# Self attention: seven tiles a block summed by transfers, merged on VectorE, and values two tiles behind the scores

**Profile.** How to read it: one execution, slowest core, us unless ns; L and a number is a source line. 1 busy time by engine, 2 the same in 40 slices (tenths; PEclk the granted TensorE clock), 3 DMA queues, 4 the chain that set the end, 5 groups by cost and what they waited for, 6 DMA issues and landing times. The chain is left out here.

```text
span 3458.4 us, 61046 instructions
## 1 busy us (share of the span) xinstructions
PE 3079.4 (89%) x25919; PEld 1415.9 (41%) x25919; DVE 2646.2 (77%) x2609; ACT 2450.7 (71%) x3030; POOL 206.1 (6%) x291
## 2 busy tenths in 40 slices
PE   4889999996978999998778999999598999999678
PEld 3744333333744333333664333333484433333254
DVE  4657899898456999988574899899665788999823
ACT  3319999995416999996533999998541899999520
POOL 1000000000000000000000000000000000000000
PEclk9999999997998999999799999999698899999879
DMA  0003454452001444544000444454100244444389
GB/s 28 1 1 74 102 113 103 100 110 73 2 0 37 102 102 106 111 96 109 14 1 1 98 105 102 102 109 97 62 1 1 61 102 102 105 102 105 86 286 361
DMA packets 61424, 291.56 MB, mean 84 GB/s; under 512 B 14976, under 2 KB 15392, under 8 KB 34000
## 3 DMA queue, kind: packets, MB, share of 16 engines
q0 software_dynamic: 32000, 218.12, 27.9%
q1 hardware_dynamic: 27984, 60.97, 5.2%
q10 hardware_dynamic: 1152, 8.39, 0.6%
HBM read 64.69 MB, written 21.43 MB: 25 GB/s over the span
## 5 line engine op out<-in xcount | busy, mean ns | idle before, releaser
L1290 DVE TENSOR_TENSOR S<-S,ring 128x2048 f32<-128x2048 f32 x768 | 1760.2, 2292 | 143.9 <-ACT ring L1270 75.2
L1270 ACT ACTIVATE ring<-ps 128x1536 f32<-128x1536 f32 x1024 | 1486.2, 1451 | 0.0
L1187 PE MATMUL ps<-ring,V 128*32 128x512 f32 x8192 | 1083.5, 606 | 1.1 <-ACT ring L1270 1.1
L1264 ACT ACTIVATE ring<-ps 128x512 f32<-128x512 f32 x1024 | 614.5, 600 | 55.5 <-PE ps L1176 32.6
L1176 PEld LDWEIGHTS ps<-qhi,khi 32*128 32x128 f32 x4096 | 197.1, 182 | 913.3 <-ACT ring L1264 851.3
L1176 PE MATMUL ps<-qhi,khi 32*128 32x512 f32 x4096 | 521.6, 498 | 49.8 <-ACT ring L1264 42.1
L1176 PE MATMUL ps<-qlo,khi 32*128 32x512 f32 x4096 | 416.8, 394 | 0.0
L1176 PE MATMUL ps<-qhi,klo 32*128 32x512 f32 x4096 | 415.0, 394 | 0.0
L1187 PEld LDWEIGHTS ps<-ring,V 128*32 128x32 f32 x8192 | 167.7, 108 | 393.8 <-issue 365.2
L853 PE MATMUL ps<-C,XT 128*128 128x512 f32 x512 | 220.8, 593 | 5.8 <-DVE C L768 5.8
L1161 POOL DMA_DIRECT2D M<-ring x160 | 135.1, 844 | 1464.1 <-ACT ring L1270 1428.4
(11 more groups left out here) (252 smaller groups left out, 2520.9 us busy)
## 6 DMA issues: line engine op xcount, KB each, us to landing
M<-ring POOLq DMA_DIRECT2D x192, 1024.0 KB, 7.0
W<-in_L_ffn_weight_dram POOLq DMA_DIRECT2D x16, 1024.0 KB, 10.4
W<-in_L_ffn_weight_dram SPq DMA_DIRECT2D x16, 1024.0 KB, 15.2
X<-in_x_dram SPq DMA_DIRECT2D x20, 512.0 KB, 5.1
t_scratch<-X SPq DMA_DIRECT2D x4, 2048.0 KB, 6.3
inverse_over_qlo<-zi_scratch SPq DMA_DIRECT2D x112, 64.0 KB, 2.0
tin<-t_scratch SPq DMA_DIRECT2D x3, 2048.0 KB, 12.3
out_dram<-tin ACTq DMA_DIRECT2D x6, 1024.0 KB, 6.0
```

The source lines that it names most:

```text
L1187: last = nc.tensor.matmul(ps[h * D:(h + 1) * D, 7, :], V[:, kt, h * D:(h + 1) * D], PR[:, t % PBUFS, h * BANK:(h + 1) * BANK], start=(kt = ...
L1264: nc.scalar.activation(PR[:, t % PBUFS, 0:BANK], ps[:, 0, :], ACT.Exp, scale=SCALE1).then_inc(sem("exp_done"), 1)
L1270: nc.scalar.activation(PR[:, t % PBUFS, BANK:H * BANK], ps[:, s:s + 3, :].rearrange("p a n -> p (a n)"), ACT.Exp, scale=SCALE1).then_inc(s ...
L1290: nc.vector.tensor_tensor(dst, dst, PR[:, t % PBUFS, :], ALU.add).then_inc(sem("tile_added"), 1)
```

**Starting point.**

| what | before |
| --- | --- |
| time, median of 3 runs | 3457.76 us (3451.18 to 3460.31) |
| the profiled execution: its time, its span | 3460.29 us, 3458.4 us |
| TensorE matmul busy | 3079.4 us (89%) |
| VectorE busy | 2646.2 us (77%) |
| ScalarE busy | 2450.7 us (71%) |
| adds of tiles into S (L1290), 768 | 1760.2 us, mean 2292 ns |
| exps of three heads (L1270), 1024 | 1486.2 us, mean 1451 ns |
| exps of one head (L1264), 1024 | 614.5 us, mean 600 ns |
| transfers into M, 192 | 1024.0 KB each, 7.0 us to landing |

**Task.**

```python
qkv = (x @ W_qkv + b_qkv).reshape(b, n, H, D, 3)
qkv = jnp.transpose(qkv, (4, 0, 2, 1, 3))
q, k, v = (qkv[0], qkv[1], qkv[2])
scale = 1.0 / np.float32(np.sqrt(e))
scores = jnp.einsum('bhnd,bhmd->bhnm', q, k) * scale
att = jax.nn.softmax(scores, axis=-1)
out = jnp.einsum('bhnm,bhmd->bhnd', att, v)
out = jnp.transpose(out, (0, 2, 1, 3)).reshape(b, n, e)
return out @ W_proj + b_proj
```

**Modification.** Seven tiles of a block, in place of six, go to M by transfers, and the first of a block is its first tile. VectorE adds M to S after tile 30 and ahead of tile 31. TensorE then makes one sum a block, of S alone, in the turn of tile 2. The values of a tile come one turn later than before, two tiles behind instead of one; the copy of the weighted values moves from tile 1 to tile 2.

```diff
-MOVED = (1, 6, 11, 16, 21, 26)
+MOVED = (0, 4, 8, 12, 16, 20, 24)
 ADDED = tuple(k for k in range(NT) if k not in MOVED)
-NMOVE, NADD = len(MOVED), len(ADDED) - 1
+NMOVE, NADD = len(MOVED), len(ADDED)
-        FIRST_VALUES = 3
+        VALUES_BEHIND, FIRST_VALUES, MERGE_AFTER = 2, 3, NT - 2
-            return i * NADD + max(ADDED.index(kt), 1)
+            return i * NADD + max(ADDED.index(kt), 1) + (kt > MERGE_AFTER)
-                def sum_moved(i):
+                def sums(i):
                     pe.wait_ge(sem("weighted_out"), i + 1)
-                    pe.wait_ge(sem("tile_moved"), 16 * NMOVE * (i + 1))
-                    for h in range(H):
-                        nc.tensor.matmul(ps[h * D:(h + 1) * D, 7, :], ones[:, 0:D], M[:, i % 2, h * BANK:(h + 1) * BANK],
-                                         start=True, stop=False)
-                def sum_added(i):
                     pe.wait_ge(sem("tile_added"), NADD * (i + 1))
                     for h in range(H):
                         last = nc.tensor.matmul(ps[h * D:(h + 1) * D, 7, :], ones[:, 0:D], S[:, i % 2, h * BANK:(h + 1) * BANK],
-                                                start=False, stop=True)
+                                                start=True, stop=True)
                     last.then_inc(sem("block_summed"), 1)
...
-                    if i and 1 <= kt < FIRST_VALUES:
-                        if kt == 1:
-                            sum_moved(i - 1)
-                        else:
-                            sum_added(i - 1)
+                    if i and kt == FIRST_VALUES - 1:
+                        sums(i - 1)
                         continue
-                    for k in range(1 if not i or kt == FIRST_VALUES else 2):
-                        if due < t:
+                    ready = min(t - VALUES_BEHIND, i * NT - 1 if i and kt < FIRST_VALUES else T - 1)
+                    for k in range(1 if i and kt == FIRST_VALUES else 2):
+                        if due <= ready:
                             values(due)
                             due += 1
-                values(T - 1)
+                while due < T:
+                    values(due)
+                    due += 1
...
-                    if i and kt == 1:
+                    if i and kt == VALUES_BEHIND:
                         take_weighted(i - 1)
...
+                def add_moved(i):
+                    dst = S[:, i % 2, :]
+                    dve.wait_ge(sem("tile_moved"), 16 * NMOVE * (i + 1))
+                    dve.wait_ge(sem("tile_added"), adds_through(i * NT + MERGE_AFTER))
+                    nc.vector.tensor_tensor(dst, dst, M[:, i % 2, :], ALU.add).then_inc(sem("tile_added"), 1)
...
                     if kt in ADDED:
                         add_tile(t)
+                    if kt == MERGE_AFTER:
+                        add_moved(i)
```

More of the change, by code:

```diff
@@ L1226, in _ @@
                         scores(t + 1)
-                    if i and 1 <= kt < FIRST_VALUES:
-                        if kt == 1:
-                            sum_moved(i - 1)
-                        else:
-                            sum_added(i - 1)
+                    if i and kt == FIRST_VALUES - 1:
+                        sums(i - 1)
                         continue
-                    for k in range(1 if not i or kt == FIRST_VALUES else 2):
-                        if due < t:
+                    ready = min(t - VALUES_BEHIND, i * NT - 1 if i and kt < FIRST_VALUES else T - 1)
+                    for k in range(1 if i and kt == FIRST_VALUES else 2):
+                        if due <= ready:
                             values(due)
                             due += 1
-                values(T - 1)
+                while due < T:
+                    values(due)
+                    due += 1
                 for i in range(NC - 1):
                     project(i)
-                sum_moved(NC - 1)
-                sum_added(NC - 1)
+                sums(NC - 1)
                 project_last()
```

**Effect.** The kernel now needs 1.4% more time.

| what | before | after |
| --- | --- | --- |
| time, median of 4 runs each | 3455.94 us (3451.18 to 3460.31) | 3507.07 us (3502.14 to 3509.95) |
| ratio to before, 95% interval | | 1.0141 (1.0119 to 1.0163) |
| span of the profiled execution | 3458.4 us | 3508.2 us |
| VectorE busy | 2646.2 us | 2646.7 us |
| ScalarE busy | 2450.7 us | 2451.1 us |

The kernel became 1.4% slower. The engines' busy times hardly moved, so the 50 us lie in waits. The costliest groups of the page after (line, engine, operation, count; busy time, mean ns of one; idle time before and its releaser) show the exps and the adds with their old durations. The merge is not among the page's groups: 32 of the former 768 adds became the 32 merges.

A forecast was written before the change was run, and what follows sets the result against it. ScalarE's exps set the self attention's pace, with VectorE nearly as full. Block ends at +23 us and image ends at +8 us were together called +30 us, giving 3488 us, range 3464 to 3504; slower 0.72.

The forecast's parts named there:

- TensorE would wait 2.2 us: At block ends, VectorE completes the sum 7.7 us after tile 31; TensorE could begin it at 5.5, so waits about 2.2.
- ScalarE 2.0 us: At block ends, ScalarE, which copies the sum inside tile 3, waits about 2.0 us.
- a double turn: Where blocks meet, TensorE catches up with one double turn instead of two, saving about 0.8 us per block end.
- the old wait for the sum: At block ends, the earlier wait for the sum, 7.1 us in all, goes away: 0.3 us saved each.
- +0.8 us an end: Net cost at each of 28 block ends, +2.0 - 0.3 - 0.8 us by its terms; +23 us together.
- what could be won: Where blocks meet, one TensorE sum, one double turn and the sum's wait go: at most about 30 us.
- the total of +30 us: Whole kernel: +23 us from 28 block ends and +8 us from image ends, together given as +30 us.
- the end of an image: At each image's end VectorE adds its outputs behind the adds, 2.1 us later: +8 us in all.
- The strongest other way: At block ends, the sum's wait is hidden or adds run closer: about 3430 us; faster as a whole had 0.14.

**Why the prediction was right in its mechanism and short in its sum.**

**The main cause** is that VectorE completes the block's sum too late. The change keeps 25 vector operations a block, but puts eight of them, seven adds and the merge, behind tile 25's exp. They take 2.38 us each while exps come every 1.89 us, so the sum is complete 7.72 us after the last exp (before the change 5.1 us at most block ends), and TensorE asks for it 2.35 us earlier. ScalarE, which sets the pace, then waits about 1.88 us or more at each of 28 block ends: 60.3 us in place of 7.1. Asking for the sum one turn later, with the values of all tiles one turn later too and the same vector work, took the kernel from 3507 to 3445.6 us, 0.4% below the kernel before; taking the merge alone out and summing M on TensorE again took it to the same 3445.6 us.

**Right: slower, and by this wait.** The forecast said that TensorE would wait 2.2 us and ScalarE 2.0 us, less 0.8 for a double turn (two tiles of values in one turn) and 0.3 for the old wait for the sum, and called this +0.8 us an end. Its terms add up to 0.9; the wait came out at 1.88 us and not 2.0, so that the slip in the sum and the error in the wait cancel, which is luck. Where the clock stayed up, a block's distance to the next grew from 63.85 to 64.68 us: +0.83 us, or 23 us over 28 ends, as forecast.

**Right: what could be won is small.** The forecast put the gain of one sum less, one double turn less and no wait for the sum at about 30 us at most. Without the merge and without any sum of M (the seven tiles that the transfers add are then missing from the denominators) the kernel took 3433.5 us against 3459.2, a gain of 26 us. The sum itself is 12 us of it: with no merge and both sums in one turn the kernel took 3445.6 us.

**Wrong: the total of +30 us.** It came out at +51 us, at 3507 us and so above the range, which ended at 3504. The step that failed is "+0.8 us each, +23 us" as the whole price of the block ends: it took the sum after TensorE's wait, and what follows the sum, at the old speed. In the profiled executions the 28 block ends cost 34.4 us, not 23. TensorE idled 2.35 us at every one of them. At nine its granted clock had fallen to the lower level when the sum began or fell while it ran, and the sum took 1.76 to 1.94 us instead of 1.07. That delays the copy by another 0.87 us (0.68 in one case). At two of the nine the clock stayed low longer and a later turn lost 1.3 us more; at a tenth end the clock fell behind the sum, and 0.8 us went there: about 11 us in all by the starts of the exps. Filling the wait with products of V with V, whose results are overwritten, brought every sum back to full speed, the time from 3507.1 to 3494.3 us, and the price of the 28 block ends to 22.9 us; so this part is shown. The 11 us are the largest term that was missed, but not the only one: the two below make another 7 to 8 us.

The Trainium skill, "TensorE: Matmul & The Clock Gate", Part 1, says that the throttled state is the default and that activity releases it. The trace agrees in this where the clock fell: it was 0.91 in the stretch of the idle wait, 0.55 in that of the sum, and 1.00 again in the next 3.5 us of work. At 18 of the 28 block ends it did not fall.

**Mis-sized: the end of an image.** Forecast 2.1 us each, measured 2.6: the block end that the forecast read has 5.49 us from the last exp to the last add, but an image's last block has 5.1. VectorE's last add ends 7.72 us after the last exp now, and the last output 18.38 us after it in place of 15.78. Four images make 10.4 us instead of 8.

**The rest.** Inside the attention the first block of an image became 0.3 to 0.8 us shorter, 2 us in all. Outside it, between the end of one attention and the next and behind the last one, the changed kernel lost 7 us (3.6 and 3.5), for which the forecast had no term. The sum over the span is 23 + 11 - 2 + 10.4 + 7 = 49.4 of the 49.8 us. The 7 us were not isolated. In the 35 us behind the first attention the granted clock is 0.74 where it was 0.79, which goes the right way. But the two kernels without the merge, whose sums wait for next to nothing, also lose 3.6 and 4.1 us between the images and 1.0 and 1.6 behind the last attention, so most of the 7 us does not come from the sum's wait.

**The strongest other way** was that the sum's wait would be hidden, for 3430 us. It was not: the wait stood at all 28 ends. Where it was hidden, with the sum asked for one turn later, the 28 block ends of the profiled execution took 29.8 us less than in the kernel before, about what the forecast called the most that could be won. But the four image ends, where no tile follows that could hide the merge, took back 10.4 us and the rest 5 us, so that the time was 3445.6 us and no lower than with no merge and both sums.

**What to carry to other kernels.**

Moving work off an engine helps only if what replaces it isn't on the chain that ends the block: here 12 us of TensorE were bought with a vector operation in front of the last add, and that cost about 74 us (3507 against 3433). Count the operations of an engine between its last input and the moment its result is asked for, not its operations a block; where they come out late, first try to ask later, which here took two constants of one line. A merge that is hidden between two blocks still shows at the end of an image: from the last exp to the last output it was 18.38 us with the merge and 15.97 with both sums on TensorE at most image ends. And an idle wait on TensorE can cost more than its length, since what follows it may run at the lower clock, as at ten of 28 block ends here.

**What the runs showed that was not expected.**

The same idle time of 2.35 us lowered the clock at ten of 28 block ends and not at the other 18; what decides it no run here shows. The kernel with the sum one turn later keeps an idle time of 0.45 us, the clock falls at none of its block ends, and its block distances are alike (62.76 to 62.94 us behind each image's first block).
